# Second attention of a four-stage block: where 1/sqrt is computed, and who adds the values' bias

### Which function is being tuned?

```python
# second attention (ctx: 64 x 77 x 128, one head of 128)
Q = einsum('bld,de->ble', layernorm(x), Wq) + bq
K = einsum('bld,de->ble', ctx, Wk) + bk
V = einsum('bld,de->ble', ctx, Wv) + bv
w = softmax(clip(einsum('bqd,bkd->bqk', Q, K) / sqrt(128), -100, 100))
x = x + einsum('bqk,bkd->bqd', w, V)
# experts
xn = layernorm(x)            # (x - mean) / sqrt(var + 1e-5)
top2 = top_k(einsum('bsd,ed->bse', xn, w_router), 2)
x = x + sum over the two chosen experts of softmax(top2) * ffn_e(xn)
```

### Which lines change?

GpSimd keeps the dispatches alone. VectorE computes 1/sqrt itself: half of var + eps, a shift and an integer subtraction for a first guess, then three Newton rounds of three operations, twelve operations on 128x4 values, each put between other operations of its list. The values' bias becomes one more matmul (a row of ones times the bias, accumulated in PSUM), and ScalarE copies the values out instead of VectorE. The order of the stages and their lags change on all four engines; ScalarE's list has one more step.

```diff
@@ -44,6 +44,8 @@
 SPARES = TILES - B * S * 2 // TT
 DEEP = 4
 COLUMNS = 3
+ROOT = 12
+GUESS = 0x5f3759df - (1 << 22) - (1 << 31)
 KMAX = B * S // TT
 WCOLS = 2 * FF + FC + D
 HIGH = 0xFFFFF000
...
@@ -1238,7 +1240,9 @@
         probsT = sb("c_probsT", [KEYS, GB * S])
         stats2 = sb("c_stats2", [128, GB, 6])
         mv2 = sb("c_mv2", [128, GB, 2])
-        veps2 = sb("c_veps2", [128, GB])
+        half_var = sb("c_half_var", [128, GB])
+        shifted = sb("c_shifted", [128, GB], I32)
+        product = sb("c_product", [128, GB])
         rstd2 = sb("c_rstd2", [128, GB])
         offset2 = sb("c_offset2", [128, GB])
         offset2_done = sem("c_offset2_done")
...
@@ -1359,24 +1363,15 @@
                 def last_one(g, p, n):
                     dispatch(g, p, GB - 1)
 
-                def second_norm(g, p, n):
-                    pool.wait_ge(aggr2_done, GB * g + GB)
-                    nc.gpsimd.tensor_tensor(veps2[:], mv2[:, :, 1], epsilons[:, 0:GB], ALU.add).then_inc(veps2_done, 1)
-                    pool.wait_ge(veps2_done, g + 1)
-                    if later(g, 1):
-                        pool.wait_ge(xn2_done, GB * g)
-                    nc.gpsimd.tensor_tensor(rstd2[:], veps2[:], halves[:, 0:GB], ALU.pow).then_inc(rstd2_done, 1)
-
                 def step(*now):
-                    at(now, 3, last_one)
-                    at(now, 2, first_three)
-                    at(now, 0, second_norm)
+                    at(now, 1, last_one)
+                    at(now, 0, first_three)
 
                 pool.wait_ge(aggr_done, GB)
                 nc.gpsimd.tensor_tensor(veps[:], last_mv[:, :, 1], epsilons[:, 0:GB], ALU.add).then_inc(veps_done, 1)
                 pool.wait_ge(veps_done, 1)
                 nc.gpsimd.tensor_tensor(rstd1[:, B - GB:], veps[:], halves[:, 0:GB], ALU.pow).then_inc(rstd_done, 1)
-                over_steps(pool, 3, step)
+                over_steps(pool, 1, step)
                 for p in range(2):
                     pool.wait_ge(sent[p], 16 * 2 * GB * G // 2)
 
...
@@ -1397,16 +1392,6 @@
                     nc.vector.scalar_tensor_tensor(offset1[:, g * GB:g * GB + GB], mv[:, :, 0], -1.0, rstd1[:, g * GB:g * GB + GB],
                                                    ALU.mult, ALU.mult).then_inc(offset1_done, 1)
 
-                def keep_values(g, p, n):
-
-                    dve.wait_ge(v_done, g + 1)
-                    if later(g, 2):
-                        dve.wait_ge(y_done, g - 1)
-                    nc.vector.tensor_tensor(v[p][:].rearrange("k (b d) -> k b d", d=D),
-                                            psV[:].rearrange("k (b d) -> k b d", d=D),
-                                            P("bv1")[0:KEYS, :].unsqueeze(1).to_broadcast([KEYS, GB, D]),
-                                            ALU.add).then_inc(v_kept, 1)
-
                 def clip(g, p, n):
 
                     dve.wait_ge(s_done, g + 1)
...
@@ -1441,9 +1426,38 @@
                     for b in range(GB):
                         nc.vector.bn_aggr(mv2[:, b, :], stats2[:, b, :]).then_inc(aggr2_done, 1)
 
+                def root(k):
+
+                    def stage(g, p, n):
+                        before = ROOT * g + k
+                        if k == 0:
+                            dve.wait_ge(aggr2_done, GB * g + GB)
+                            nc.vector.tensor_scalar(half_var[:], mv2[:, :, 1], EPS, 0.5, ALU.add, ALU.mult).then_inc(rstd2_done, 1)
+                        elif k == 1:
+                            dve.wait_ge(rstd2_done, before)
+                            nc.vector.tensor_scalar(shifted[:], half_var[:].bitcast(I32), 1, None,
+                                                    ALU.logical_shift_right).then_inc(rstd2_done, 1)
+                        elif k == 2:
+                            dve.wait_ge(rstd2_done, before)
+                            if later(g, 1):
+                                dve.wait_ge(xn2_done, GB * g)
+                            nc.vector.tensor_scalar(rstd2[:].bitcast(I32), shifted[:], -1, GUESS, ALU.mult,
+                                                    ALU.add).then_inc(rstd2_done, 1)
+                        elif k % 3 == 0:
+                            dve.wait_ge(rstd2_done, before)
+                            nc.vector.tensor_tensor(product[:], rstd2[:], rstd2[:], ALU.mult).then_inc(rstd2_done, 1)
+                        elif k % 3 == 1:
+                            dve.wait_ge(rstd2_done, before)
+                            nc.vector.tensor_tensor(product[:], product[:], half_var[:], ALU.mult).then_inc(rstd2_done, 1)
+                        else:
+                            dve.wait_ge(rstd2_done, before)
+                            nc.vector.scalar_tensor_tensor(rstd2[:], product[:], 1.5, rstd2[:], ALU.subtract,
+                                                           ALU.mult).then_inc(rstd2_done, 1)
+                    return stage
+
                 def second_offset(g, p, n):
 
-                    dve.wait_ge(rstd2_done, g + 1)
+                    dve.wait_ge(rstd2_done, ROOT * (g + 1))
                     if later(g, 1):
                         dve.wait_ge(xn2_done, GB * g)
                     nc.vector.scalar_tensor_tensor(offset2[:], mv2[:, :, 0], -1.0, rstd2[:], ALU.mult, ALU.mult
...
@@ -1538,29 +1552,40 @@
                     nc.vector.tensor_copy(slot[p][:], slotf[:]).then_inc(slot_done, 1)
 
                 def step(*now):
-                    at(now, 4, add_one)
-                    at(now, 4, first_weight)
-                    at(now, 4, find_places)
-                    at(now, 4, second_weight)
-                    at(now, 4, pick_places)
-                    at(now, 4, add_picked)
                     at(now, 4, as_slots)
-                    at(now, 2, invert)
-                    at(now, 3, second_offset)
-                    at(now, 1, clip)
-                    at(now, 4, count)
-                    at(now, 1, find_max)
-                    at(now, 2, finish_attention)
-                    at(now, 0, keep_values)
-                    at(now, 2, second_stats)
+                    at(now, 2, root(6))
+                    at(now, 3, keep_logits)
+                    at(now, 2, root(7))
+                    at(now, 1, invert)
+                    at(now, 2, root(8))
+                    at(now, 3, two_largest)
+                    at(now, 2, root(9))
+                    at(now, 3, their_experts)
+                    at(now, 2, root(10))
+                    at(now, 3, mark)
+                    at(now, 2, root(11))
+                    at(now, 3, choose)
+                    at(now, 2, second_offset)
+                    at(now, 1, finish_attention)
+                    at(now, 3, find_gap)
+                    at(now, 1, second_stats)
+                    at(now, 3, find_places)
+                    at(now, 1, second_aggregate)
+                    at(now, 0, clip)
+                    at(now, 3, count)
+                    at(now, 0, find_max)
+                    at(now, 1, root(0))
+                    at(now, 3, add_one)
+                    at(now, 1, root(1))
+                    at(now, 3, pick_places)
+                    at(now, 1, root(2))
+                    at(now, 3, first_weight)
+                    at(now, 1, root(3))
+                    at(now, 3, add_picked)
+                    at(now, 1, root(4))
                     at(now, 3, set_numbers)
-                    at(now, 2, second_aggregate)
-                    at(now, 3, keep_logits)
-                    at(now, 3, two_largest)
-                    at(now, 3, their_experts)
-                    at(now, 3, find_gap)
-                    at(now, 3, mark)
-                    at(now, 3, choose)
+                    at(now, 3, second_weight)
+                    at(now, 1, root(5))
 
                 over_steps(dve, 4, step)
                 dve.wait_ge(fill_done, G + 1)
...
@@ -1628,6 +1653,12 @@
                     if later(g, 1):
                         act.wait_ge(l_done, g)
                     nc.scalar.copy(xn2T[:], psX[:]).then_inc(x2T_kept, 1)
+
+                def keep_values(g, p, n):
+                    act.wait_ge(v_done, g + 1)
+                    if later(g, 2):
+                        act.wait_ge(y_done, g - 1)
+                    nc.scalar.copy(v[p][:], psV[:]).then_inc(v_kept, 1)
 
                 def exp_gap(g, p, n):
                     act.wait_ge(gap_done, g + 1)
...
@@ -1643,18 +1674,19 @@
                         nc.scalar.copy(drow[p][j][:, :, 0:D], xn2[:]).then_inc(row_copied, 1)
 
                 def step(*now):
+                    at(now, 1, keep_xT)
+                    at(now, 5, copy_rows)
                     at(now, 4, second_normalise)
-                    at(now, 1, keep_xT)
+                    at(now, 5, exp_gap)
+                    at(now, 0, normalise)
                     at(now, 4, keep_x2T)
+                    at(now, 1, keep_k)
```

(32 more changed lines are left out.)

### What does the profiler show before the change?

How to read it: one execution, slowest core, us unless ns; L and a number is a source line. 1 busy time by engine, 2 the same in 40 slices (tenths; PEclk the granted TensorE clock), 3 DMA queues, 4 the chain that set the end, 5 groups by cost and what they waited for, 6 DMA issues and landing times. The chain is left out here.

```text
span 1011.2 us, 23780 instructions
## 1 busy us (share of the span) xinstructions
PE 876.7 (87%) x6119; PEld 786.4 (78%) x6119; DVE 626.3 (62%) x2044; ACT 609.8 (60%) x1292; POOL 667.5 (66%) x598
## 2 busy tenths in 40 slices
PE   5799999999999996999978777754699999999992
PEld 2798888988888984888866566643599999999992
DVE  3678887888888884677557666655145444444441
ACT  2656666667666664777487777751365555555560
POOL 4746666667576545455317777777388888888875
PEclk9879999999999999999998778766699999999996
DMA  7445556556554525000022222222155555555543
GB/s 204 131 126 138 145 151 153 154 154 155 137 154 133 153 57 201 1 1 1 25 68 86 85 81 78 81 79 88 45 72 68 70 73 71 70 69 72 72 61 28
DMA packets 125484, 95.89 MB, mean 95 GB/s; under 512 B 31777, under 2 KB 117794, under 8 KB 125282
## 3 DMA queue, kind: packets, MB, share of 16 engines
q1 hardware_dynamic: 100354, 76.78, 28.5%
q0 software_dynamic: 24960, 18.11, 13.3%
q10 hardware_dynamic: 128, 0.53, 0.2%
HBM read 56.95 MB, written 40.69 MB: 97 GB/s over the span
## 5 line engine op out<-in xcount | busy, mean ns | idle before, releaser
L1876 POOL DMA_INDIRECT out<-d_y,d_numbers x144 | 226.2, 1571 | 60.6 <-issue 38.2
L733 PEld LDWEIGHTS a_psO<-a_vx,a_probsT 128*128 128x128 f32 x1280 | 158.7, 197 | 29.0 <-POOL a_vx L387 14.5
L733 PE MATMUL a_psO<-a_vx,a_probsT 128*128 128x72 f32 x1280 | 166.0, 279 | 15.4 <-POOL a_vx L387 15.0
L374 POOL TENSOR_TENSOR a_kbd<-a_kfour,par 128x1232 fp32r<-128x1232 f32 x64 | 143.2, 2269 | 54.5 <-DMA a_kfour<-k_parts 51.1
L1942 ACT ACTIVATE d_hT<-d_psU,d_w 128x256 f32<-128x256 f32 x288 | 130.5, 474 | 66.7 <-PE d_psU L1982 62.4
L1991 PEld LDWEIGHTS d_psY<-d_w,d_hT 128*128 128x128 f32 x1152 | 151.0, 192 | 7.3
L1350 POOL DMA_INDIRECT rows<-c_drow,c_slot x128 | 124.0, 968 | 42.6 <-issue 38.5
L1991 PE MATMUL d_psY<-d_w,d_hT 128*128 128x128 f32 x1152 | 151.6, 275 | 0.0
L1982 PE MATMUL d_psU<-d_xT,d_w 128*128 128x256 f32 x576 | 149.9, 384 | 0.9 <-ACT d_xT L1936 0.9
L472 DVE TENSOR_REDUCE a_most<-a_psS 128x8 f32<-128x616 f32 x128 | 101.2, 791 | 36.4 <-PE a_psS L708 36.1
L611 ACT ACTIVATE a_probs<-a_shifted 128x616 f32<-128x616 f32 x128 | 91.4, 714 | 49.8 <-DVE a_shifted L476 49.6
(11 more groups left out here) (213 smaller groups left out, 1504.5 us busy)
## 6 DMA issues: line engine op xcount, KB each, us to landing
a_qfour<-q_parts SPq DMA_DIRECT2D x128, 128.0 KB, 2.9
a_kfour<-k_parts SPq DMA_DIRECT2D x64, 154.0 KB, 3.3
d_xt<-rows SPq DMA_DIRECT2D x72, 130.0 KB, 2.3
W<-weights SPq DMA_DIRECT2D x8, 578.0 KB, 7.0
X<-x_in SPq DMA_DIRECT2D x16, 256.0 KB, 3.0
q_parts<-a_qh SPq DMA_DIRECT2D x16, 256.0 KB, 3.4
q_parts<-a_ql SPq DMA_DIRECT2D x16, 256.0 KB, 2.4
out<-X SPq DMA_DIRECT2D x16, 256.0 KB
```

Of the source, the lines that this page charges most:

```text
L374: nc.gpsimd.tensor_tensor(kbd[p][:, b].rearrange("p j (h k) -> p j h k", k=KEYS), k4[:, :, b * KEYS:(b + 1) * KEYS].unsqueeze(2).to_broadc ...
L733: last = mm(psO[:, half * 128:half * 128 + VALUES], probsT[u % 2][:, c * 128:(c + 1) * 128], vx[p][:, c, 2 * b + half, 0:VALUES], start=c ...
L1876: nc.gpsimd.indirect_dma_start(out, bass.IndirectOffsetOnAxis(ap=numbers[k][:, j:j + 1].bitcast(U32), axis=0), y[k][:, j, :], None, comput ...
```

### What were the times without the change?

| | us |
|---|---|
| median of three runs | 1012.37 |
| profiled execution, its own time | 1013.01 |
| its span in the trace | 1011.2 |
| first dispatch of stage C begins | 530.70 |
| last dispatch of stage C ends | 712.50 |
| busy from 551 to 595 us (44 us): TensorE | 34.11 |
| the same, ScalarE | 33.23 |
| the same, VectorE | 28.70 |
| the same, GpSimd | 34.36 |

### What was expected?

The prediction took GpSimd to bound the kernel where the change acts: a gain of some 13 us in the steps, less 3 us for a later first dispatch, makes about 10 us, so 1002 us, range 991 to 1014.

### Did it help?

About level: a run takes 0.48% more time than it did.

The changed kernel took 1013.97 us (median of 20 runs, 1006.77 to 1020.20) beside 1010.84 us for the kernel before (20 runs, 1002.92 to 1013.97): a ratio of 1.0048, with a 95% interval from 1.0028 to 1.0068, or some 5 us more (the medians alone differ by 3.1 us). The profiled execution took 1011.74 us, its span is 1010.0 us. Times within a kernel are read from one profiled execution of each.

What follows compares the result with a forecast made beforehand.

Steps and rivals of the forecast that it cites:

- 13 us gained in fifteen steps: Dispatching part: a step falls from 11.44 to about 10.5 us, some 0.9 us x 15 = 13 us.
- longer lags and the root's chain of twelve dependent operations: Start of the dispatching part: these make the first dispatch later, by an estimated 3 us.
- GpSimd bounded the kernel: Dispatching part: GpSimd is never without work in a step of 11.44 us; eight dispatches take 10.1 us.
- the 1.3 us of add and pow: GpSimd, each step: add and pow with gaps take about 1.3 us, so at most 18 us can go.
- The step of 10.5 us: Dispatching part: with waits between engines remaining, a step takes about 10.5 us instead of 11.44.
- 10.2 us of work a step: TensorE, dispatching part: 8.9 us busy plus at most 1.5 for the bias matmul, near 10.2 beside GpSimd's 10.1.
- The prices of single operations: Dispatching steps: 0.16 us for each root operation, 0.57 for ScalarE's copy, at most 1.5 for the bias matmul.
- the load on VectorE: VectorE, each step: twelve operations more, the 0.68 us bias addition less, about +1.2 us, from 7.5 to near 8.7.
- The rival named in the prediction: Dispatching steps of 11.6 us or more, 5 us later start: about 1020 us; slower by over 0.3% had chance 0.14.

### Why was the prediction wrong?

The forecast was 10 us faster: 13 us gained in fifteen steps (a step is the turn of one of the sixteen groups), less 3 us for a later start. The kernel became 0.48% slower, some 5 us. In the profiles the dispatches, from the first scatter of rows by GpSimd to the last, shrank by 9.2 us, and the first one came 12.8 us later. Of the 15 us between forecast and result, the start makes up 9.8, the smaller gain 3.8, and the last 1.4 are scatter in what follows the dispatches.

- **The main cause: the new order of the stages makes the first dispatch 12.8 us later, and that is more than the loop gains.** From GpSimd's last pow ahead of the second attention to the first dispatch took 27.3 us before and 40.0 after. With GpSimd's pow put back and the new order and bias matmul kept, it took 39.9 us, the dispatches 180.8 us beside 181.8 before, and the kernel was 1.09% slower than before (0.73 to 1.44). In the new order it took 40.0 us with the bias back on VectorE, too, and 43.4 with the bias left out; in the old order it took 29.5 us with the root (1/sqrt) on VectorE and 32.5 with all the new arithmetic. So it is mainly the order, with its lags: in the old order the arithmetic added 2.2 to 5.2 us. The prediction had this term, "longer lags and the root's chain of twelve dependent operations", at an estimated 3 us. That is the step that failed. It was worked out from no row: the lists could have been followed from the first group, which now reaches the clip 4.9 us later and needs 6.9 us instead of 1.6 from the choice of experts to the slots. A lower clock of TensorE has a part in the first of these (0.61 of full in the first 8 us, 1.00 before), but it isn't needed for a late start: with the bias back on VectorE it was 0.79 there and then 1.00 for 24 us.

- **GpSimd bounded the kernel: true, but a second bound lay right beneath.** The prediction took the 1.3 us of add and pow as what could be gained if other engines had room, and looked at their busy time. With the root on VectorE and nothing else changed, the kernel took 1.0002 of its time before (0.9975 to 1.0029), with 182.0 us of dispatches where it had been 181.8. The 23.5 us that VectorE had waited for the pow from 560 to 680 us became 23.0 us of waiting for TensorE's scores: a ring of waits through the in-order lists took 11.57 us a step, GpSimd 11.44. Some 0.16 us of the ring are operations of the root, so without them it is an estimated 11.4. Busy shares of 65 to 78% say nothing of such a ring. The Trainium skill, page "Perfetto Trace Analysis", section "Identifying the Most-Contended Engine", says that the engine with the highest occupancy is the one to optimize first; here GpSimd had the highest (63.0 of 80 us), and relieving it alone gained nothing. The section after it in the Trainium skill, "Optimization Strategy", asks for the semaphores behind an engine's gaps, and that leads on here: GpSimd's gaps, with the root on VectorE, are 19.2 us of waiting for the slots, the places of the rows, from VectorE.

- **The new order does break that ring.** With the root on VectorE the dispatches took 172.6 us in the new order (bias on TensorE) and 182.0 in the old one. With the pow on GpSimd the new order has 180.8. Root and order are worth something only together: 9.2 us, where the prediction had about 13.

- **The step of 10.5 us was 10.9, since TensorE became the bound.** The prediction put TensorE at 10.2 us of work a step (its own terms, 8.9 and 1.5, add up to 10.4), close to GpSimd's 10.1, and that was right in kind: in twelve steps it was busy 10.48 us a step after 8.70 before, and from 560 to 640 us 77.4 of 80 us, 97%, at a granted clock of 0.70 to 0.74. Leaving the bias out brought the step to 10.42 us, the dispatches to 166.8 us and the kernel to 0.9974 of the one before (0.9941 to 1.0007), 3 to 7.5 us faster than with it, by the medians and by the ratios. So the second cause is the price of the bias on TensorE, 2 x 634 ns a step on the engine that now sets it.

- **The prices of single operations were right, the load on VectorE was not.** An operation of the root took 154 to 205 ns (foreseen 160), the copy 573 ns (565). The Trainium skill, page "VectorE: DVE Perf Modes", section "The TRN2 errata — SBUF-src ops pay a fixed extra latency per instruction", says that VectorE's operations on SBUF run slower than specified by a fixed cost per instruction, not by a constant factor; the trace fits a cost that hardly depends on the size: 161 ns for 128x4 and 189 ns for 128x32, eight times the values. But twelve of them, put between others, load VectorE by less than their sum of 1.9 us: with the root alone moved it was busy 117.74 us in fifteen steps after 105.91, 0.8 us a step more. In the trace one starts before its unrelated neighbour has ended (one of 0.16 us at 535.09 us of the changed kernel, the next at 535.16); where they stand in one piece, as for the first group, they start 0.20 us apart.

- **The rival named in the prediction** was a step of 11.6 us or more, from TensorE's clock and interleaved lists, and a later start of 5 us, for 1020 us. Its side was right, its longer step did not come, and the start alone cost more than twice what it had.

What stays open is which part of the new order, the lags or the lists, makes the start long, and how much of a shorter start would be gained at the end. With GpSimd's pow back, where GpSimd sets the pace, the late start went into the end in full. Where TensorE sets it, that isn't shown: a different order in the first steps alone, with the lags kept, moved the first clip 4.3 us forward, still gave a start of 45.7 us and a ratio of 1.0139 (1.0078 to 1.0200), but in its profile just 1.2 of the 5.7 us of longer start reached the end. Two runs whose starts count above were longer for another reason: with all the new arithmetic in the old order the kernel took 1066.95 us, and with the bias back on VectorE in the new order 1032.92 us. By their waits a copy or an addition at the end of a list held up the engine behind it in both (ScalarE's copy waited 38.3 us for TensorE, TensorE 17.9 us for VectorE's addition, from 560 to 680 us).

### What carries over to other kernels?

When work moves off the engine that bounds a software pipeline, follow the waits of one whole step around all in-order lists, with the moved work taken out: the next ring may be as long, here 11.57 us beside 11.44. When the change also reorders or deepens the pipeline, follow the first group through the new lists and count the microseconds to its last stage; with 16 groups a start that is 12.8 us longer outweighs 0.5 us gained in each step. An engine that gets work for the sake of balance becomes the bound when its load reaches the old bound's, so price it at the clock that it is granted there.

### What did the runs show of the hardware?

TensorE's granted clock stayed between 0.66 and 0.83 of full in every 11 us piece from 529 to 661 us of the changed kernel, that is, it went between its two levels of 1.2 and 2.4 GHz (of single microseconds, those from 603, 607 and 611 had 0.50, those from 599 and 615 had 1.00), although the engine was shown busy 10.0 to 10.9 of 11 us in each. Before, with 7.7 to 9.1 us busy, it was between 0.60 and 1.00 there. A busier TensorE wasn't granted more clock in this stage.

In both old-order and new-order kernels the price of GpSimd's dispatch stayed the same, 0.96 us and 0.30 us to the next, whether VectorE ran the twelve additional operations beside it (0.964 us with the root alone moved, 0.962 in the changed kernel) or not (0.972).
